# Cross-attention and expert layer: rewritten first loads, wide causal masks inside the row maximum, a shorter top-4 choice

### What is the reference?

```python
def _L0_xattn_ref(Q, K, V, Wq, Wk, Wv, Wo, bq, bk, bv, bo):
    q = (Q @ Wq.T + bq).reshape(B, S, H, Dh).transpose(0, 2, 1, 3)   # k, v alike
    A = jnp.einsum('bhqd,bhkd->bhqk', q, k) / np.sqrt(Dh)
    A = jnp.where(causal, A, -jnp.inf)
    out = jnp.einsum('bhqk,bhkd->bhqd', jax.nn.softmax(A, axis=-1), v)
    return out.transpose(0, 2, 1, 3).reshape(B, S, E) @ Wo.T + bo

def _L0_ffn_ref(x, shared_up, shared_down, routed_up, routed_down, router_w):
    shared = jnp.einsum('tse,she->th', gelu(jnp.einsum('th,seh->tse', xt, shared_up)), shared_down)
    probs = jax.nn.softmax(xt @ router_w.T, axis=-1)
    topk_p, topk_i = jax.lax.top_k(probs, 4)
    gate = jnp.zeros_like(probs).at[jnp.arange(T)[:, None], topk_i].add(topk_p)
    act = gelu(jnp.einsum('th,reh->tre', xt, routed_up)) * gate[:, :, None]
    return shared + jnp.einsum('tre,rhe->th', act, routed_down)

x = x + _L0_xattn_ref(_layernorm(x), ctx_1024, ctx_1024, ...)
x = x + _L0_ffn_ref(_layernorm(x), ...)
```

### What does the change do?

- First loads: wk, bk and the contexts of batches 0 and 1 are loaded by ScalarE's DMA queue, contexts get three buffers and are loaded a batch ahead, the operand copies of the first half of batch 0 are shared by two queues. The expert weights get tiles of their own, are loaded in turn 2, and are split into high and low parts in thirds during turns 3 and 4. Norms of later tokens move to turns 1 to 3. The bias product moves into turn 1. TensorE runs 10 and then 16 products on a zero tile before the first work and at the end of turn 0.
- Wide masks: the mask product of the 8 wide units is gone; VectorE adds the mask and takes the maximum in one instruction per head.
- The choice: instead of indices compared with expert numbers, the four maxima are removed from a copy of the logits, both copies are exponentiated, and the difference is the gate. Its last two steps move to GpSimd. The cast of the middle part of q and k moves from VectorE to ScalarE from batch 2 on.

```diff
-            for dst, src in ((wq_sb, wq_t), (wk_sb, wk_t), (bq_sb, bq), (bk_sb, bk)):
+            for dst, src in ((wq_sb, wq_t), (bq_sb, bq)):
                 sp.dma_start(dst[:, :], src).then_inc(w_in, 16)
+            for q in range(1, len(X_PARTS)):
+                load_x(q)
...
                 for n, (a, b) in enumerate(PAIRS):
+                    if (c, half) == (0, 0) and n % 2 == 1:
+                        continue
                     sp.dma_start(qk_op[side][pair_rows[n], heads, :, :], qk[rows, a:b + 1:b - a, :]).then_inc(op_in[half], 16)
...
-                    load_ctx(0, 0, ctx_in)
-                    load_x(1)
-                    load_ctx(1, 1, ctx1_in)
...
-                    for q in range(2, len(X_PARTS)):
-                        load_x(q)
+                if turn.at == 2:
                     for dst, src in ((up_f[:, 0:P], sup_t), (up_f[:, P:NCH * P], rup_t), (dn_f[:, 0:E], sdown),
...
+            act.dma_start(wk_sb[:, :], wk_t).then_inc(w_in, 16)
+            act.dma_start(ctx[0][:, :], ctx_t[:, 0:S]).then_inc(ctx0_in, 16)
+            act.dma_start(bk_sb[:, :], bk).then_inc(w_in, 16)
+            act.dma_start(ctx[1][:, :], ctx_t[:, S:2 * S]).then_inc(ctx1_in, 16)
...
+            def operands_0():
+                act.wait_ge(zeros_set[0], 2)
+                act.wait_ge(qk_lo, 1)
+                for n, (a, b) in enumerate(PAIRS):
+                    if n % 2 == 1:
+                        act.dma_start(qk_op[0][pair_rows[n], 0:H // 2, :, :], qk2[0][0:P // 2, a:b + 1:b - a, :]).then_inc(op_in[0], 16)
...
+        w_units = {(3, 1): ("up", 0), (3, 4): ("up", 1), (3, 7): ("up", 2), (4, 1): ("dn", 0), (4, 4): ("dn", 1), (4, 7): ("dn", 2)}
...
+                    c = turn.batch(0)
+                    if t == QK_TICK + 2 and c is not None and c >= 2:
+                        act.wait_ge(qk_less, 2 * c + 2)
+                        nc.scalar.copy(qk2[turn.side(0)][:, 1:5:3, :], qk_res[:, :, :]).then_inc(qk_mid, 1)
...
-                    mm(v[:, :, P:2 * P], id_b[:, :], fut[:, :].unsqueeze(1).to_broadcast([P, 2, P]), start=True, stop=False,
-                       skip_group_check=True)
                     for n, h in enumerate(heads):
-                        last = mm(v[:, n, :], q_op[side][0:MROW0, h, P:2 * P], k_op[side][0:MROW0, h, :], start=False,
-                                  stop=(n == 1), skip_group_check=True)
+                        last = mm(v[:, n, :], q_op[side][0:MROW0, h, P:2 * P], k_op[side][0:MROW0, h, :], start=True, stop=True)
...
-                            src = psum[:, BANK_M + t % MB, :].rearrange("p (j k) -> p j k", j=2)
-                            dst = mx[turn.side(1)][:, 1, J * g + 2 * u:J * g + 2 * u + 2]
+                            dve.wait_ge(m_max, maxima_done(c, t - 2) if t >= 2 else maxima_done(c - 1, UNITS + t - 2))
+                            for n in range(2):
+                                h = J * g + 2 * u + n
+                                nc.vector.tensor_tensor_reduce(masked[:, 2 * (t % 4) + n, :], psum[:, BANK_M + t % MB, S * n:S * n + S],
+                                                               fut_w[:, :], 1.0, -3.0e38, ALU.add, ALU.max,
+                                                               mx[turn.side(1)][:, 1, h:h + 1]).then_inc(m_max, 1)
...
-                    for a in range(QB):
-                        nc.vector.max_index(top_i[:, a, :], top[:, a, :], lg[:, a, :]).then_inc(r_step, 1)
...
+                    for a in range(QB):
+                        nc.vector.match_replace(lgs[:, a, 1, :], top4[:, a, :], lgs[:, a, 0, :], NONE).then_inc(r_step, 1)
                     after(6)
+                    nc.vector.tensor_tensor(lgm[:, :, :, :], lgs[:, :, :, 0:NR],
+                                            top[:, :, 0:1].unsqueeze(3).to_broadcast([P, QB, 2, NR]), ALU.subtract).then_inc(r_step, 1)
...
+            def warm_up(n):
+                for _ in range(n):
+                    mm(psum[:, BANK_M + 2, :], warm[:, 0:P], warm[:, :], start=True, stop=True)
...
+            pe.wait_ge(warm_set, 1)
+            warm_up(10)
             pe.wait_ge(id_in, 16)
...
                 if turn.at == 0:
-                    pe.wait_ge(c_in, 16 * 9)
-                    pe.wait_ge(bv_spread, 1)
-                    mm(psum[:, BANK_B, 0:E], bv_all[:, :], wo_sb[:, :], start=True, stop=True).then_inc(bv_ps, 1)
-                    pe.wait_ge(bo_done, 1)
+                    warm_up(16)
```

More of the change, by code:

```diff
@@ L132, in xattn_moe_kernel @@
         halfs = sb("halfs", [P, NTT], F32)
-        ctx2 = [sb(f"ctx{s}", [E, S], F32) for s in range(2)]
+        ctx = [sb(f"ctx{n}", [E, S], F32) for n in range(3)]
         qk2 = [sb(f"qk{s}", [P, 6, S], BF16) for s in range(2)]
@@ L144, in xattn_moe_kernel @@
         probs = [sb(f"probs{g}", [P, J * S + J * P], F32) for g in range(G)]
-        up_f, dn_f = probs[2][:, 0:NCH * P], probs[3][:, 0:NCH * E]
+        up_f, dn_f = sb("up_f", [E, NCH * P], F32), sb("dn_f", [P, NCH * E], F32)
+        warm = sb("warm", [P, BANK], BF16)
         o_raw = sb("o_raw", [P, G, S], F32)
@@ L279, in projection, with xn_bank @@
             return turn if t == unit and turn.batch(0) is not None else None
[L282 removed]
+        xn_units = {(0, 9): 1, (1, 6): 2, (2, 5): 3, (3, 5): 4}
+        late_x = {2: 3, 3: 4}
+        add_bo_units = {(2, 2): 0, (2, 5): 1, (2, 8): 2, (3, 8): 3}
+        def xn_bank(q):
+            return BANK_PV - q % 2 if q < 3 else BANK_A
+        WTHIRD = NCH // 3 * P
+        w_units = {(3, 1): ("up", 0), (3, 4): ("up", 1), (3, 7): ("up", 2), (4, 1): ("dn", 0), (4, 4): ("dn", 1), (4, 7): ("dn", 2)}
+        w_order = {at: n + 1 for n, at in enumerate(w_units)}
         users = {
[L287 removed]
+            BANK_A: [("qk", 0, qk_less, 2, 2), ("router", 4, r_step, RSTEPS, 3), ("v", 1, v_read, 1, 1), ("gates", 4, gt_read, 1, 2)],
             BANK_B: [("max1", 2, mt_read, 2, 2), ("xn2", 4, xh_done, 1, 1), ("max0", 1, mt_read, 2, 1), ("rden", 3, att_done, 1, 1),
@@ L393, in _ @@
         def _(pool):
+            nc.gpsimd.memset(warm[:, :], 0.0).then_inc(warm_set, 1)
             nc.gpsimd.memset(zero[:, :], 0.0).then_inc(zero_set, 1)
@@ L407, in rstd_1, with lo_part @@
                 nc.gpsimd.tensor_tensor(rs1[:, tiles], var1[:, tiles], halfs[:, tiles], ALU.pow).then_inc(rstd1, 1)
-            def lo_part(dst, full, high, n=slice(None)):
+            def lo_part(dst, full, high, n):
                 return nc.gpsimd.tensor_tensor(dst[:, n], full[:, n], high[:, n].bitcast(F32), ALU.subtract)
@@ L455, in turn_of @@
                             select(c, n)
[L456 to L460, removed]
+                    if (turn.at, t) in add_bo_units:
+                        add_bo(add_bo_units[turn.at, t])
+                    if (turn.at, t) == (0, 9):
+                        rstd_1(2)
+                    if t == 1 and turn.at in late_x:
+                        rstd_1(late_x[turn.at])
+                    if (turn.at, t) in w_units:
+                        which, n = w_units[turn.at, t]
+                        pool.wait_ge(w_hi, w_order[turn.at, t])
+                        lo_part(*((up_l, up_f, up_h) if which == "up" else (dn_l, dn_f, dn_h)), slice(WTHIRD * n, WTHIRD * (n + 1)))\
+                            .then_inc(w_lo, 1)
                     p = projection(turn, t, QK_TICK + 1)
@@ L463, in turn_of @@
                         project(p)
+                    if (turn.at, t) == (0, QK_TICK + 1):
+                        for side in range(2):
+                            nc.gpsimd.memset(v_op[side][:, :, :, :], 1.0).then_inc(v_ones_set, 1)
                     c = turn.batch(4)
@@ L476, in turn_of @@
                     nc.gpsimd.memset(g_parts[:, :, 2:, :].bitcast(F32), 0.0).then_inc(g_zero, 1)
[L477 to L481, removed]
+                    nc.gpsimd.memset(spr[:, :].bitcast(F32), 0.0).then_inc(spr_zero, 1)
             pool.wait_ge(half_set, 1)
@@ L485, in _ @@
             rstd_1(0)
-            nc.gpsimd.memset(qk_op[0][:, H // 2:H, :, :].bitcast(F32), 0.0).then_inc(zeros_set[0], 1)
+            nc.gpsimd.memset(fut_w[:, 0:P], 0.0).then_inc(fut_zero, 1)
+            nc.gpsimd.memset(lgs[:, :, :, NR:], NONE).then_inc(fill_set, 1)
+            nc.gpsimd.memset(top4[:, :, TOPK:], NONE).then_inc(fill_set, 1)
+            nc.gpsimd.memset(rden_h[:, :], 0.0).then_inc(pads_set, 1)
+            for half in range(2):
+                nc.gpsimd.memset(m_parts[half][:, :, MROWS:, :].bitcast(F32), 0.0).then_inc(pads_set, 1)
             rstd_1(1)
-            nc.gpsimd.memset(spr[:, :].bitcast(F32), 0.0).then_inc(spr_zero, 1)
             attention(pool, turn_of)
@@ L566, in turn_of @@
                                              scale=float(DH) ** -0.5).then_inc(s_exp, 1)
-                    if t == 0 and c is not None:
+                    if t == (0 if last_scores(turn) else 1) and c is not None:
                         read_maxima(c, 1)
@@ L570, in turn_of @@
```

(67 more changed lines are left out.)

102 lines of the change are left out of this document (52 added, 50 removed).

### What did one profiled run look like?

One profiled execution on the slowest core, in us unless ns is written; L12 is line 12 of the kernel. 1 busy time (PEld: TensorE's weight loads), 2 busy tenths in 40 slices (PEclk: granted clock), 3 DMA queues, 4 the chain that ended last, 5 costly groups with the idle time before them and its releaser, 6 DMA issues.

```text
span 222.9 us, 4917 instructions
## 1 busy us (share of the span) xinstructions
PE 189.6 (85%) x1610; PEld 139.7 (63%) x1610; DVE 172.6 (77%) x456; ACT 146.7 (66%) x277; POOL 94.0 (42%) x177
## 2 busy tenths in 40 slices
PE   0650979899799999999999998779969989999992
PEld 0330657667567777777777784457847858787871
DVE  5559796976788989989899995237777688787781
ACT  8373315767567676776776868865947976777661
POOL 8429901895546647466475566721111000000000
PEclk9999988999999999999999999999979999999999
DMA  3387303032331331322312300100000010010011
GB/s 79 92 256 229 94 23 92 12 105 68 82 102 45 93 92 47 104 62 76 97 42 80 88 4 4 29 6 24 4 1 0 3 49 0 0 47 0 0 49 47
DMA packets 23735, 12.97 MB, mean 58 GB/s; under 512 B 4696, under 2 KB 23400, under 8 KB 23712
## 3 DMA queue, kind: packets, MB, share of 16 engines
q1 hardware_dynamic: 23616, 12.65, 20.5%
q0 software_dynamic: 96, 0.03, 0.1%
HBM read 3.86 MB, written 1.05 MB: 22 GB/s over the span
## 4 chain that ended last, share of the span: by engine, by line
PE 55%; DVE 18%; issue 10%; ACT 6%; SPq 5%; DMA 3%; POOL 2%; DVEq 0%; ACTq 0%; POOLq 0%
DVE sb_mx L754 6%; PE psum L942 6%; PE psum L903 4%; PE psum L924 3%; PE psum L860 3%; PE psum L863 3%; PE psum L861 3%; PE psum L843 3%; PE psum L844 3%; PE psum L845 3%; PE psum L852 3%; DMA sb_x<-in_x 2%; PE psum L910 2%; PE psum L900 2%; PE psum L945 2%
## 5 line engine op out<-in xcount | busy, mean ns | idle before, releaser
L754 DVE TENSOR_REDUCE sb_mx<-psum 128x2 f32<-128x512 f32 (+1 forms) x96 | 62.9, 679 | 9.7 <-PE psum L910 5.9
L565 ACT ACTIVATE sb_probs<-psum 128x512 f32<-128x512 f32 x96 | 55.6, 604 | 19.1 <-PE psum L924 18.0
L420 POOL TENSOR_SCALAR_AFFINE_SELECT sb_probs<-sb_probs 128x256 f32<-128x256 f32 (+1 forms) x96 | 45.0, 483 | 36.9 <-ACT sb_probs L565 36.3
L645 DVE TENSOR_TENSOR sb_probs<-sb_probs,psum 128x512 f32<-128x512 f32 x32 | 21.9, 684 | 11.1 <-ACT sb_probs L509 10.8
L509 ACT ACTIVATE sb_probs<-psum 128x512 f32<-128x512 f32 x36 | 21.5, 599 | 13.2 <-PE psum L845 13.1
L903 PE MATMUL psum<-sb_qk_op 96*128 96x256 bf16 x128 | 26.0, 286 | 0.0
L900 PE MATMUL psum<-sb_fut,sb_id_b 128*128 128x256 bf16 x64 | 18.4, 287 | 8.4 <-issue 6.9
L924 PE MATMUL psum<-sb_qk_op 128*128 128x256 bf16 x128 | 24.4, 272 | 0.9 <-ACT sb_probs L565 0.7
L652 DVE TENSOR_TENSOR sb_hid_l<-sb_probs,sb_hid_h 128x512 fp32r<-128x512 f32 x36 | 24.7, 686 | 0.3
L515 ACT CAST sb_hid_h<-sb_probs 128x512 fp32r<-128x512 f32 x36 | 22.2, 616 | 2.9 <-DVE sb_probs L645 2.9
L942 PE MATMUL psum<-sb_probs,sb_v_op 128*32 128x256 f32 x256 | 20.5, 391 | 0.8 <-ACT sb_o_raw L540 0.8
(11 more groups left out here) (113 smaller groups left out, 402.0 us busy)
## 6 DMA issues: line engine op xcount, KB each, us to landing
sb_qk_op<-sb_qk SPq DMA_DIRECT2D x96, 64.0 KB
sb_ctx<-in_ctx_t SPq DMA_DIRECT2D x8, 128.0 KB, 2.3
sb_num<-sb_o_raw SPq DMA_DIRECT2D x8, 128.0 KB, 2.1
out<-sb_o_raw SPq DMA_DIRECT2D x4, 256.0 KB, 2.3
sb_x<-in_x SPq DMA_DIRECT2D x3, 256.0 KB, 5.8
sb_probs<-in_rup_t SPq DMA_DIRECT2D x1, 512.0 KB, 5.8
sb_probs<-in_rdown SPq DMA_DIRECT2D x1, 512.0 KB, 6.2
sb_x<-in_x SPq DMA_DIRECT2D x2, 128.0 KB, 2.4
```

The source lines that it names most:

```text
L420: nc.gpsimd.affine_select(out=v, in_=v, compare_op=ALU.is_ge, fill=0.0, base=0, pattern=[[0, v.shape[1]], [1, P]], channel_multiplier=-1). ...
L565: nc.scalar.activation(probs[g][:, u * BANK:(u + 1) * BANK], psum[:, BANK_S + n % SB, :], ACT.Exp, scale=float(DH) ** -0.5).then_inc(s_exp, 1)
L645: nc.vector.tensor_tensor(hid[buf[k]], gel[buf[k]], psum[:, 3 + k % 2, :], ALU.mult)\
L754: nc.vector.tensor_reduce(dst, src, AX, ALU.max).then_inc(m_max, 1)
```

### What were the times without the change?

| what | value |
|---|---|
| time, median of 3 (lowest, highest) | 227.21 us (225.5, 228.1) |
| profiled execution: its time / its span | 224.78 us / 222.9 us |
| busy in the span: TensorE / VectorE / ScalarE / GpSimd | 189.6 / 172.6 / 146.7 / 94.0 us |
| busy in 84 to 108 us: TensorE / VectorE / ScalarE / GpSimd | 23.67 / 22.87 / 16.45 / 15.25 us of 24 |
| TensorE busy in 0 to 8, 8 to 16, 16 to 20, 20 to 28 us | 1.42, 4.63, 0.23, 5.16 us |
| mean share of the DMA engines in 16 to 20 us | 0.89 |
| granted TensorE clock: in 28 to 36 us / over the span | 0.79 / 0.984 |
| share of the chain that ended last: TensorE / VectorE / issue | 55% / 18% / 10% |

### Did it help?

The edit cost 1.6% of the run time.

The changed kernel takes 227.57 us (median; 226.1 to 229.55) where the kernel before takes 224.71 us beside it: a ratio of 1.0157, 95% interval 1.0128 to 1.0185. It is slower by 1.6 per cent, where 223.5 us, faster, was forecast. The ratio leaves out executions over 1.5 per cent above the fastest of their kernel, the medians keep them, so the two differ a little.

A forecast was written before the change was run, and what follows sets the result against it. TensorE and VectorE were taken to bound the middle together, the first operands' copies the head. From 227.2 us, -5.7 for the head and +2.3 for the turns gave 223.8; predicted 223.5 us, range 218.5 to 229.5.

The forecast's parts named there:

- The tail is unchanged.: End of the kernel: the forecast expected no change there and put no term for it in the sum.
- The first loads: Head: copies start about 2 us earlier, land about 4 us sooner still, less perhaps 1 us for warm-ups; -5 to -6 us.
- The steady turns: Five or six full turns: VectorE grows about 0.9 us, each turn about 0.5 us longer; +2 to +3 us.
- TensorE and VectorE bind the turn together: Middle of the kernel, 84 to 108 us: both bound it, busy 23.67 and 22.87 of 24 us.
- The strongest way to slower: Full turns: fused instructions cost 0.5 us each, VectorE's turn grows 2.5 us, some 12 us over six; about 232 us.

### Why was the prediction wrong?

The main cause of the slower time is the new choice of experts, at the kernel's end. With the old choice put back, all else as changed, the kernel is level with the one before (ratio 1.0001 against 1.0157), and the new choice alone on the kernel before costs 1.1 per cent (1.0108, interval 1.0018 to 1.0198). That the rest of the change is only level, and not faster, has causes of like size: norms moved into full turns, and 16 warm-up products, give back what loads and masks gain. With the norms moved back as well, the time is 0.9748 of the kernel before.

That the time, 227.57 us, lies between the forecast's bounds of 218.5 and 229.5 is luck. The forecast started from 227.2 us, the median of three executions; over 19 the kernel before takes 224.71. What was forecast is a gain of 1.6 per cent, and the kernel lost 1.6.

- **"The tail is unchanged."** This is the step that failed and that made the kernel slower: the sum had nothing for the end of the kernel. The choice of experts was priced by VectorE's time in a full turn alone, at 0.3 us saved (its instructions take about 1.36 us there from start to start instead of 1.57, yet the turn is 14.23 us with the new choice and 14.07 with the old), and its result was not followed to its reader at the end. There four GpSimd operations in a row (0.25, 0.24, 0.58 and 0.25 us) stand where two did (0.21 and 0.25). TensorE waits 1.39 us for the last gates and not 0.45. Behind the longer wait its clock is at the lower of its two levels (1.2 instead of 2.4 GHz; granted 0.67 in 184 to 188 us, 1.00 before), and products take 0.63 us for 0.40. One block of the expert layer takes 19.14 us for 16.66: 0.9 us of that is wait, the rest is slower products. With the new choice alone it takes 19.19, with the old one 16.67. With only the last two gate steps moved back to VectorE it takes 16.92 us, so these two steps are 2.2 us of the 2.5; that the exponentials come a unit later has at most the rest. The stretch ahead of these blocks grew as well, from 30.25 to 32.08 us, and is 28.71 with the old choice, again with products at the lower level; but the new choice alone shows no loss there (29.80), so that part hangs on more than the choice. The Trainium skill, page "TensorE: Matmul & The Clock Gate", section "What's actually happening", says that the array's clock is gated by how busy TensorE has been lately. The trace agrees, in that the level fell right behind the last gates in all three kernels with a wait of 1.38 or 1.39 us there, and in none of those with 0.45 to 0.67. A wait alone does not tell it: one of 1.71 us at 150 us was followed by the lower level in the changed kernel and not in the one with the choice alone.
- **The first loads were to gain 5 to 6 us.** That second queues and less traffic bring the operands early was right, and nearly its price: without the 16 warm-up products the first maximum product started at 17.43 us, 5.4 us earlier where about 6 had been forecast (the copies were queued 1.1 us earlier, not 2). But the warm-up products were put at 1 us and took 5.68: they hold TensorE from 17.39 to 23.07 us while the operands wait, and the first maximum product started at 22.91 us (22.84 before, where it was the mask's). Without them the whole ratio was 1.0051 and not 1.0157, though turn 1 then ran at the lower clock level. So the warm-ups cost more than the clock they bring.
- **The late norms were no term of the sum.** They had been done in turns 0 and 1, where VectorE has time (in the changed kernel it is busy 2.0 of the 8 us from 16 to 24), and were moved to turns 1 to 3; in turns 2 and 3 it is at its limit (7.9 of 8 us from 36 to 44). There four norm instructions take 2.44 us instead of 1.11, beside a GpSimd that works; TensorE waits 2.19 us for them and then runs some products at the lower level. Turn 2 began 3.5 us earlier than before and turn 4 0.9 us later. With the norms back in turns 0 and 1 (and the old choice) turns 2 and 3 took 28.99 us instead of 32.56. The Trainium skill, page "SBUF — State Buffer", section "SBUF: two separate sides", says that VectorE in a mode that uses two ports and GpSimd lock one pair of ports against each other for whole instructions. The trace agrees as far as it goes: 2.44 us beside a busy GpSimd, 1.11 beside an idle one; and in the kernel with the choice alone one norm instruction took 2.86 us, from 25.43 us on, beside one of GpSimd from 25.58 to 28.20 us, and the three behind it 0.33 each. It does not show the mode.
- **The steady turns were to cost 2 to 3 us.** Wrong in sign. The fused instruction (mask addition and maximum in one) was put at 0.40 us from start to start and took 0.34, as the plain addition that the same estimate started from; 16 times 0.06 us is about the 0.9 us by which VectorE's turn was to grow (of which 0.6 us of idle time would have left 0.3 a turn, not 0.5). A turn went from 14.58 to 14.23 us, and from the start of turn 4 to the last products with the values 79.05 us became 77.47. That TensorE and VectorE bind the turn together was right: TensorE is now busy 22.85 of 24 us, VectorE 23.55. The gain is not the masks' by themselves: with the masks alone the turn takes 14.50 us, with loads and late work alone 14.47, with both 14.07. Why only both together gain is open.
- **The strongest way to slower** was sought in fused instructions of 0.5 us each, 12 us over six turns. The ratio did rise, but for the reasons above.

What stays open: the masks alone on the kernel before were timed at 1.0123 (1.0039 to 1.0206, four executions), while their trace shows a full turn of 14.50 us against 14.58 and only the start longer, by 0.6 us. Loads and late work alone were at 1.0117, the two together at 1.0001, so the parts do not add up. A part of this is seen: the late work overfills turns 2 and 3, and there the masks' relief of TensorE is worth 3.5 us. Which of the copies, the weights' splitting and the clock make up the rest of those turns was not taken apart. How much the norms cost is less sure than that they do: moved back, the profiled span fell by 1.4 us and the median by 3.8.

### What carries over to other kernels?

Price a step by the chain it stands in at each place where it runs: the same choice of experts takes about 0.2 us less of VectorE in a full turn and makes a block at the end 2.5 us longer, because its reader is TensorE and the longer wait there also cost clock. Before moving early work "out of the way", look at which engine has room at the place it goes to; here VectorE had it at the head and not in turn 2. Let warm-up products end before the operands land: here 16 of them put off to 22.91 us what could start at 17.43.

### What did the runs show of the hardware?

- The fused add-and-maximum of 128x256 from PSUM, with its read of the maximum (0.08 us), costs 0.34 us from start to start, no more than a plain addition (0.42 us busy, 0.34 from start to start).
- Behind a wait of TensorE of 1.38 to 1.39 us for the last gates, products ran at the lower clock level in all three kernels that had it: the changed one, the one without the 16 warm-ups and the one with the choice alone. Waits of 0.45 to 0.67 us at the same place had none behind them in the six others. At 150 us the same wait of 1.71 us had them in the changed kernel and not in the one with the choice alone, so what TensorE did before the wait counts too.
- Four 128x128 fp32 norm instructions took 1.10 to 1.12 us beside an idle GpSimd, and 1.84 to 3.63 us beside a busy one. In the slowest group a single one took 2.86 us (25.43 to 28.29 us) beside a GpSimd instruction that ran from 25.58 to 28.20 us, and the three others 0.33 us each.
